# Attention scores and running maxima from two fp32r parts instead of three bf16 parts, two heads in the two row halves of the array

## The diff under test

Q and K are kept as two fp32r parts (high and rest), stacked to 48 rows; heads 0 and 1 of a quad lie on partitions 0 to 63, heads 2 and 3 on partitions 64 to 127. A score matmul has 50 rows (48 and two rows of the maxima), and the two matmuls of a pair go to the two halves of the array's rows. A unit is now two heads wide: two banks, reduced by one VectorE instruction of 2 x 512 (68 units a quad, four in a quad of each of "off" reduced in two instructions). The ring `fill` has two slots of two banks where it had three of one bank. The transposes of the maxima and of the outputs pass through the same ring, where they had a bank of their own. Scores stay in three banks, one wait for a pair. GpSimd no longer makes parts of the maxima. The projection makes two parts (one copy, one subtraction) where it made three (two copies, two subtractions). The order of a quad is a fixed string: S a pair of scores, F a unit, W a weighing, R a read-out, O a transpose of outputs, M one of maxima.

```diff
-EPS_ROWS = 96
-MROWS = 3
-KROWS = EPS_ROWS + MROWS
+def group_units(g):
+    units = [("diag", g, hp) for hp in range(2)] + [("off", g, hp) for hp in range(2)] + [("off2", g)]
+    return units + [("full", g, t4, hp, part) for part in range(g) for t4 in range(4) for hp in range(2)]
+SB = 3
+SLOTS_F = 2
+QROWS = 16 * 3
+KROWS = QROWS + 2
+ORDER = "SFSFSFSWSFSWRFSFSWSOFSWSFWSFWFRSFSFSWSFFSWFSWSFOSWSFFSWSFSFSWSFSFWSFWRSFFSWSFFSWSFWSFOSWSFSFSFWSFWSMFSFSFSWFMSWSFFSWSFSFSWSFWSFWRSFFSWSFFSWSFSFSOSWFSFWFSWSFMSWSFFSWSFSFFSWSFFSWFSWSFFSWSFFSWSFFSWSFSWSM"
...
-                        nc.scalar.copy(parts[:, i % RS, 0], pj[:, i % RS]).then_inc(part1, 1)
-                        if i:
-                            copy_part2(b, i - 1)
+                        nc.scalar.copy(parts[:, i % RS, 0], pj[:, i % RS]).then_inc(part1, 1)
...
-        Q = sb("Q", [P, 2, NC, QH, CH], BF16)
-        K = sb("K", [P, 2, NC, QH, CH], BF16)
+        Q = sb("Q", [P, 2, NC, 2, CH], F32R)
+        K = sb("K", [P, 2, NC, 2, CH], F32R)
-        fill = ps("fill", [P, FB, CH], F32)
+        fill = ps("fill", [P, SLOTS_F, 2, CH], F32)
-        turn = ps("turn", [P, CH], F32)
...
+                def reduce_unit(n, slot, unit):
+                    dve.wait_ge(slot_filled, n + 1)
+                    kind, g = unit[:2]
+                    both = fill[:, slot]
+                    if kind == "full":
+                        t4, hp, part = unit[2:]
+                        last = nc.vector.tensor_reduce(maxima[:, g, :, hp, t4, part], both, AXX, ALU.max)
...
+                    last.then_inc(slot_taken, 1)
...
+                def fill_unit(n, slot, pr, par, unit):
+                    at_least(pe, slot_taken, n - 1)
...
+                    if kind == "full":
+                        t4, hp, part = unit[2:]
+                        for a in range(2):
+                            last = mm(out[:, a], q[a][:, g, hp, t4 * P:(t4 + 1) * P], k[a][:, part, hp], start=True, stop=True)
+                    elif kind == "diag":
+                        hp = unit[2]
+                        for a in range(2):
+                            mm(out[:, a], identb[:], maskb.rearrange("p t k -> p (t k)"), start=True, stop=False, skip_group_check=True)
+                        for t4 in range(4):
+                            block = slice(t4 * P, (t4 + 1) * P)
+                            for a in range(2):
+                                last = mm(out[:, a, block], q[a][:, g, hp, block], k[a][:, g, hp, block],
+                                          start=False, stop=t4 == 3, skip_group_check=True)
...
+                def score(q, pr, par, s, hp):
...
+                    n = s * QH + 2 * hp
+                    at_least(pe, probs_ready, pair_read_before(q, par, n, SB, NS * QH))
+                    for a in range(2):
+                        r0 = 64 * a
+                        last = mm(scores[:, bank(n + a, par, SB, NS * QH), c0:CH],
+                                  K[r0:r0 + KROWS, par, kt // 4, hp, kt % 4 * P:(kt % 4 + 1) * P],
+                                  Q[r0:r0 + KROWS, par, qc, hp, c0:CH], start=True, stop=True)
+                    last.then_inc(scores_ready, 1)
```

More of the change, by code:

```diff
@@ L76 @@
 STEPS = steps_of_quad()
 NS = len(STEPS)
[L78 to L81, removed]
-LAG = 2
[L85 to L167, removed]
@@ L170 @@
[L170 to L173, removed]
+SB = 3
+NP = 4
+SLOTS_F = 2
+GROUP_ORDER = (3, 0, 1, 2)
+FULL_SLOTS, OFF_SLOT, DIAG_SLOT, MAX_SLOTS = 3, 3, 4, 5
+QROWS = 16 * 3
+KROWS = QROWS + 2
+LAG = 2
+ORDER = "SFSFSFSWSFSWRFSFSWSOFSWSFWSFWFRSFSFSWSFFSWFSWSFOSWSFFSWSFSFSWSFSFWSFWRSFFSWSFFSWSFWSFOSWSFSFSFWSFWSMFSFSFSWFMSWSFFSWSFSFSWSFWSFWRSFFSWSFFSWSFSFSOSWFSFWFSWSFMSWSFFSWSFSFFSWSFFSWFSWSFFSWSFFSWSFFSWSFSWSM"
@@ new lines, with prologue @@
+PROLOGUE_M_LAG = 2
+def prologue():
+    out, due = [], []
+    for g in range(NC - 1):
+        for i, u in enumerate(group_units(g)):
+            out.append(("F", u, i == len(group_units(g)) - 1))
+            due = [(d - 1, m) for d, m in due]
+            if due and due[0][0] == 0:
+                out.append(("M", due.pop(0)[1], None))
+        due.append((PROLOGUE_M_LAG, g))
+    return out + [("M", m, None) for _, m in due]
+PROLOGUE = prologue()
+P0 = len(PROLOGUE)
+USES = sum(t in "FMO" for t in ORDER)
@@ new lines, with quad_list @@
+assert USES % 2 == 0 and P0 % 2 == 0
+def quad_list(kind):
+    fills = [(u, i == len(group_units(g)) - 1) for g in GROUP_ORDER for i, u in enumerate(group_units(g))]
+    out, at, n = [], dict.fromkeys("SWFMOR", 0), 0
+    for t in ORDER:
+        i = at[t]
+        at[t] += 1
+        back = (t == "W" and i < LAG) or (t in "RO" and i == 0)
+        nxt = (t == "F" and fills[i][0][1] != NC - 1) or (t == "M" and i > 0)
+        x = {"S": (i // 2, i % 2), "W": (i - LAG) % NS, "F": fills[i % len(fills)],
+             "M": GROUP_ORDER[i % NC], "O": (i - 1) % NC, "R": (i - 1) % NC}[t]
+        if (kind == "first" and back) or (kind == "last" and nxt) or (kind == "tail" and not back):
+            continue
+        out.append((t, x, back, nxt, n if t in "FMO" else None))
+        n += t in "FMO"
+    if kind == "first":
+        out = [(t, x, k, y, u + 1 if u is not None else u) for t, x, k, y, u in out]
+    if kind == "tail":
+        used = len([1 for e in quad_list("last") if e[4] is not None])
+        out = [(t, x, k, y, u + used - USES if u is not None else u) for t, x, k, y, u in out]
+    return out
@@ L176, in bank, with use_of, slot_of, pair_read_before @@
+LISTS = {kind: quad_list(kind) for kind in ("first", "middle", "last", "tail")}
+def use_of(kind, tok, x):
+    return next(e[4] for e in LISTS[kind] if e[0] == tok and (e[1] if tok != "F" else e[1][0]) == x)
+def slot_of(u):
+    return (P0 - 1 + u) % SLOTS_F
 def bank(i, par, banks, per):
     return (i + par * per) % banks
[L181 to L186, removed]
+def pair_read_before(q, par, i, banks, per):
+    def past(j):
+        if j >= banks:
+            return j - banks + 1
+        return max(m for m in range(per) if bank(m, 1 - par, banks, per) == bank(j, par, banks, per)) + 1 - per
+    return q * per + max(past(i), past(i + 1))
@@ L253, in build_project @@
         RS = 4
-        parts = sb("parts", [P, RS, 3, CH], BF16)
-        rest = sb("rest", [P, RS, CH], F32)
+        parts = sb("parts", [P, RS, 2, CH], F32R)
         vst = sb("vst", [P, 2, NC, 4, QH * VW], F32)
@@ L502, in loop_quads, with number @@
+        ROWS_SENT = 16 * 4
+        QK_SENT = 16 * 8
+        LAST_USE = P0 - 1 + USES * NQ
+        def number(q, u):
+            return q * USES + (P0 - 1 + u)
         def loop_quads(eng, body):
-            body(0, 0, True)
-            body(0, 1, True)
+            body(0, 0, LISTS["first"])
+            body(0, 1, LISTS["middle"])
             with eng.Fori(1, NQ // 2 - 1) as i:
-                body(i, 0, True)
-                body(i, 1, True)
-            body(NQ // 2 - 1, 0, True)
-            body(NQ // 2 - 1, 1, False)
@@ L512, in events_of @@
-        def events_of(q, more):
-            first = isinstance(q, int) and q == 0
-            return [e for e in EVENTS if not (first and e[0].endswith("_prev"))
-                    and (more or not for_next(e))]
-        def for_next(e):
-            kind, x = e
-            return (kind == "unit" and UNITS[x][0] < NC - 1) or (kind in ("finish", "turn_max", "take_max") and x < NC - 1)
-        def split(kind):
-            return (kind[:-5], 1) if kind.endswith("_prev") else (kind, 0)
+                body(i, 0, LISTS["middle"])
@@ L527, in columns @@
+                body(i, 1, LISTS["middle"])
+            body(NQ // 2 - 1, 0, LISTS["middle"])
+            body(NQ // 2 - 1, 1, LISTS["last"])
+            body(NQ // 2, 0, LISTS["tail"])
         def columns(s):
@@ L555, in body, with rows @@
-                def body(pr, par, more):
+                def rows(par, g, taken):
+                    sp.wait_ge(slot_taken, taken)
+                    for a in range(2):
+                        for r in range(2):
+                            at = 64 * a + QROWS + r
+                            sp.dma_start(Q[at:at + 1, par, g].rearrange("o h s -> o (h s)").bitcast(F32),
+                                         mparts[8 * a:8 * a + 8, g, r].bitcast(F32)).then_inc(rows_in[par][g], 16)
+                def body(pr, par, todo):
@@ L556, in body @@
                     q = pr * 2 + par
-                    if more:
-                        at_least(sp, scores_ready, q * NS * QH)
+                    if todo is LISTS["tail"]:
+                        return
+                    if todo is not LISTS["last"]:
+                        at_least(sp, scores_ready, q * NS * 2)
                         load(q + 1, 1 - par)
@@ L561, in body @@
                         load_v(q + 1, 1 - par)
-                    rows(q, par, [NC - 1])
+                    kind = "last" if todo is LISTS["last"] else "first" if todo is LISTS["first"] else "middle"
```

(130 more changed lines are left out.)

263 lines of the change are left out of this document (97 added, 166 removed).

## The computation

```python
x = L0_attn_x                                        # (4, 2048, 256) float32
qkv = jnp.einsum('bsd,ndh->bnsh', layernorm(x), W_qkv)
q, k, v = jnp.split(qkv, 3, axis=-1)                 # 16 heads of 16
attn = jnp.einsum('bnqh,bnkh->bnqk', q, k) * 0.25
attn = softmax(attn + causal_mask)
out = jnp.einsum('bnqk,bnkh->bnqh', attn, v).reshape(B, -1, S)
x = x + jnp.einsum('bds,nhd->bsd', out, W_out)
x = x + moe(layernorm(x))
```

## The kernel as it stood

| What | Before |
|---|---|
| Median of 3 runs | 3682.65 us (3681.87 to 3687.23) |
| Profiled execution, span | 3681.2 us |
| TensorE matmul busy | 3375.9 us (92%) |
| VectorE busy | 2302.6 us (63%) |
| ScalarE busy | 1846.3 us (50%) |
| Reduction of `fill` (VectorE), 2240 | 1387.4 us |
| Exponentials (ScalarE), 2560 | 1169.5 us |
| `fill` matmuls, 2560 | 828.1 us |
| `scores` matmuls, 2560 | 749.2 us |

### Its profile

The page is one execution under the profiler, slowest core; times in us unless marked ns, Lnnn a source line. Parts: engine busy times, 40 slices in busy tenths (PEclk is TensorE's granted clock), DMA queues, the critical chain, the costliest instruction groups (busy, mean ns, idle before and its releaser), DMA issues. The chain is left out here.

```text
span 3681.2 us, 65173 instructions
## 1 busy us (share of the span) xinstructions
PE 3375.9 (92%) x20570; PEld 2006.1 (54%) x20570; DVE 2302.6 (63%) x4417; ACT 1846.3 (50%) x3838; POOL 710.6 (19%) x834
## 2 busy tenths in 40 slices
PE   6869999999999999999999559999999999999980
PEld 4543333333333333333333248888888888888870
DVE  5648888888788888888885683333333333333335
ACT  3534766766666766767677453333333333333320
POOL 0010111111111111111111011414232332424210
PEclk9987999999999999999999859999999999999995
DMA  6662111122111122111110511202111111201008
GB/s 217 195 190 60 50 41 37 54 60 59 48 49 34 49 59 60 47 57 30 45 59 13 217 46 30 69 24 70 46 47 47 47 51 42 72 25 48 29 18 365
DMA packets 93656, 257.94 MB, mean 70 GB/s; under 512 B 20224, under 2 KB 44800, under 8 KB 84736
## 3 DMA queue, kind: packets, MB, share of 16 engines
q1 hardware_dynamic: 75072, 202.17, 17.0%
q0 software_dynamic: 15360, 41.96, 3.6%
q10 hardware_dynamic: 2880, 9.44, 0.6%
HBM read 147.86 MB, written 104.86 MB: 69 GB/s over the span
## 5 line engine op out<-in xcount | busy, mean ns | idle before, releaser
L658 DVE TENSOR_REDUCE maxima<-fill 128x1 f32<-128x512 f32 (+3 forms) x2240 | 1387.4, 669 | 258.8 <-PE fill L725 144.3
L646 ACT ACTIVATE probs<-scores 128x512 f32<-128x512 f32 (+3 forms) x2560 | 1169.5, 541 | 597.5 <-PE scores L768 595.4
L725 PE MATMUL fill<-K,Q 96*128 96x512 bf16 (+3 forms) x2560 | 828.1, 359 | 25.6 <-POOL K L579 19.7
L768 PE MATMUL scores<-Q,K 99*128 99x512 bf16 (+3 forms) x2560 | 749.2, 351 | 37.3 <-ACT probs L646 18.7
L782 PE MATMUL acc<-probs,V 128*32 128x512 f32 (+3 forms) x5120 | 603.1, 543 | 0.4
L1336 DVE TENSOR_TENSOR X<-X,gu 128x512 f32<-128x512 f32 x320 | 220.1, 688 | 562.3 <-ACT X L1298 562.3
L1298 ACT ACTIVATE X<-gu 128x512 f32<-128x512 f32 x320 | 191.3, 598 | 655.6 <-PE gu L1381 655.6
L1381 PE MATMUL gu<-x_hi,w_lo 128*128 128x512 f32 x1280 | 506.5, 396 | 0.0
L1381 PE MATMUL gu<-x_hi,w_hi 128*128 128x512 f32 x1280 | 501.7, 392 | 4.5 <-issue 2.4
L1381 PE MATMUL gu<-x_lo,w_hi 128*128 128x512 f32 x1280 | 505.1, 395 | 0.4 <-issue 0.4
L725 PEld LDWEIGHTS fill<-K,Q 96*128 96x128 bf16 x2560 | 249.9, 98 | 417.9 <-DVE maxima L658 284.0
(11 more groups left out here) (164 smaller groups left out, 2895.7 us busy)
## 6 DMA issues: line engine op xcount, KB each, us to landing
vstore<-vst SPq DMA_DIRECT2D x16, 1024.0 KB, 4.0
V<-vstore SPq DMA_DIRECT2D x16, 1024.0 KB, 17.0
yrows<-zeros SPq DMA_DIRECT2D x16, 1024.0 KB, 4.1
y_again<-yrows SPq DMA_DIRECT2D x16, 1024.0 KB, 27.1
qparts<-parts SPq DMA_DIRECT2D x64, 192.0 KB, 2.7
kparts<-parts SPq DMA_DIRECT2D x64, 192.0 KB, 2.7
Q<-qparts SPq DMA_DIRECT2D x64, 192.0 KB
K<-kparts SPq DMA_DIRECT2D x64, 192.0 KB
```

What stands on the lines that cost most here:

```text
L646: nc.scalar.activation(probs[:, s % NP, h, c0:CH], scores[:, bank(s * QH + h, par, SB, NS * QH), c0:CH], ACT.Exp, scale=SCALE).then_inc(pr ...
L658: nc.vector.tensor_reduce(maxima[:, g, h:h + n, t4, part], fill[:, bank(i, par, FB, NU), 0:n * w].rearrange("p (h w) -> p h w", w=w), AXX, ...
L725: last = mm(fill[:, bank(i, par, FB, NU), at:at + w], Q[0:EPS_ROWS, par, g, h, t4 * P:(t4 + 1) * P], K[0:EPS_ROWS, par, part, h, 0:w], sta ...
L768: mm(scores[:, bank(n, par, SB, NS * QH), c0:CH], K[0:KROWS, par, kt // 4, h, kt % 4 * P:(kt % 4 + 1) * P], Q[0:KROWS, par, qc, h, c0:CH], ...
```

## Expected

It took VectorE to bound a quad: 89 us plus 8 of waits is 97, 12 less than before, times 16 = 190 us, with about 5 us from the projection; 3490 us, 8 in 10 between 3385 and 3610.

## Timing with the edit

The edit cost 1.3% of the run time.

The changed kernel takes 3733.11 us (median of 4 runs, 3721.11 to 3738.3) against 3682.81 before (median of 4 runs): a ratio of 1.0131, 95% interval 1.0108 to 1.0153. It is slower by 1.3%, outside the range forecast.

The account below looks back on a forecast made before the run.

Parts of the forecast that it names:

- The row halves run side by side, so TensorE's need falls from 109 to 79 us a quad: Attention: score and unit matmuls, 30 us each a quad, both halve, weighing untouched; TensorE needs about 109 - 30 = 79 us.
- VectorE then sets the pace, at 89 us a quad: Attention: VectorE, 92.7 us a quad, saves about 4 us by 76 instructions instead of 140, and bounds the quad at 89.
- 8 us of waits a quad from the coarser handoffs: Attention: two ring slots shared with transposes, and score pairs on three banks, add 8 us of waits, making 97 a quad.
- The strongest way to the other side: TensorE, now waiting more, is granted less than 0.99, 3780 us: Attention: fp32r halves do not overlap or TensorE's clock falls; its work stays about 109 us plus waits; chance of slower 0.09.
- The projection gains about 5 us: Projection: a copy and a subtraction a group dropped, but TensorE and transfers hold it and writes grow a third; about 5 us.

## Looking back

### Why the prediction was wrong

The forecast was 3490 us (3385 to 3610), faster with a chance of 0.88; measured were 3733.11, slower by 1.3%. Below, chunk times are the distances between ScalarE's read-outs of `acc`; full clock is a granted clock of 1.00, half clock 0.50, and the trace has no other level.

**The main cause of the slower time: scores are handed over in pairs.** Both score matmuls of a pair wait until ScalarE has left two of three banks, and ScalarE sees neither head until both are done. With this handoff alone undone, each head waiting for its own bank and handed over by itself, and the fp32r parts, the row halves, the wide units and the fixed order kept, the kernel took 3662.06 us: 71 less than the changed kernel, and 0.64% less than the kernel before (ratio 0.9936, 0.9913 to 0.9959). Two profiles side by side (spans 3736.5 and 3660.7) say how. At full clock a quad fell from 102.2 to 100.5 us, 24 us over 14 quads. The other 42 us of those 14 quads (1536.1 against 1470.4 us) go with the time at half clock, which fell from 256 to 123 us. The last quad fell from 116.9 to 99.9 us, its granted clock rising from 0.71 to 0.88. The first quad ended 6.8 us later, of which 4.5 lie ahead of attention. At a single step the handoff costs next to nothing at full clock: in the last quad a full step takes 2.62 us with pairs and 2.61 with heads singly (2.40 in the kernel before). The waits of TensorE's weight loads for ScalarE, from 700 to 1900 us (total, times, longest), are the sign to look for; the changed kernel:

```profile
PEld scores L735 <- ACT probs L593: 414.9, 661, 1.7
```

and the kernel before:

```profile
PEld scores L768 <- ACT probs L646: 175.5, 407, 1.0
```

and with heads handed singly:

```profile
PEld scores L742 <- ACT probs L600: 343.0, 567, 1.7
```

Much of the time that the halves freed on TensorE came back as waits in its own order, some 38 us a quad against 16 (414.9 and 175.5 us in 1200 us, about 11 quads); handing heads singly takes back a third of the increase. (Waiting for one bank and signalling each head were undone together; what each is worth was not told apart.) That such waits bring the clock down is read from the order of events, and one run bears it out: with an extra matmul put into the wait of every pair, the clock no longer fell at quad ends inside the loop. The Trainium skill, "TensorE: Matmul & The Clock Gate", section "A second HAM failure mode: psum-queue depth-cycling", describes small idle times between groups of matmuls that make the clock go back and forth; the trace agrees, with 20.5 us at 0.50 behind a quad's end after records that had thinned to 8.86 of 10 us.

**"The row halves run side by side, so TensorE's need falls from 109 to 79 us a quad."** Side by side they do run: in the timeline below a pair of scores ends at 847.84 us and the pair of a unit at 848.07, 0.23 us for two matmuls of 512 columns, where one took 0.22. That the need falls by 30 us, and TensorE drops off the path, is the step that failed. A quad at full clock fell by 4.4 us only, and TensorE still sets the larger part of its pace: 17.6 us of extra matmuls a quad, issued where TensorE waited, lengthened it by 10.7, and 4.7 us of weighing taken out of chunk 3 shortened that chunk by 2.9. Some 60% of what TensorE is given or spared shows either way. One reason stands in the timeline of the changed kernel:

```profile
847.34 0.19 PEld L735 LDWEIGHTS scores<-Q,K 50*128 50x128 f32 x2 [0.84 <-ACT probs L593]
847.34 0.50 PE L735 MATMUL scores<-Q,K 50*128 50x512 f32 x2
847.44 0.19 PEld L691 LDWEIGHTS fill<-K,Q 48*128 48x128 f32 x2
847.67 0.40 PE L691 MATMUL fill<-K,Q 48*128 48x512 f32 x2
```

A pair that had to wait takes 0.50 us, and the unit behind it starts 0.33 us after it. In the kernel before, a matmul that had to wait took 0.39, and the next one started 0.22 us after it:

```profile
1101.70 0.10 PEld L725 LDWEIGHTS fill<-K,Q 96*128 96x128 bf16 x1 [0.84 <-DVE maxima L658]
1101.71 0.39 PE L725 MATMUL fill<-K,Q 96*128 96x512 bf16 x1
...
1101.93 0.49 PE L768 MATMUL scores<-Q,K 99*128 99x256 bf16 x3
```

Behind a wait the loads of weights stand in sight, and by shape such a load takes 199 ns, that of the bf16 parts took 98:

```profile
L735 PEld LDWEIGHTS scores<-Q,K 50*128 50x128 f32 x1730 | 175.1, 199 | 457.6 <-ACT probs L593 414.9 <-issue 39.9
```

and before:

```profile
L768 PEld LDWEIGHTS scores<-Q,K 99*128 99x128 bf16 x1752 | 158.2, 98 | 290.7 <-ACT probs L646 175.5 <-issue 30.9
```

At 0.1 us for each of the 661 waits in 1200 us that is, as an estimate, 6 us a quad of the 30 that were to be freed; no run isolates it. The Trainium skill, "TensorE: Matmul & The Clock Gate", section "Weight-path perf modes", has the fast load of weights for types other than FP32 only, about twice as fast as measured there; it does not name fp32r, but the two rows fit.

**"VectorE then sets the pace, at 89 us a quad."** Wrong. With the reductions of the 48 full units cut to half their columns, 25 us a quad less for VectorE, the chunks at full clock stayed at 7.3, 19.4, 30.6 and 44.7 us (7.4, 19.4, 30.6 and 44.8 in the changed kernel). ScalarE does not set it either: with 9.4 us of exponentials taken out of chunk 3, it fell by 1.5.

**"8 us of waits a quad from the coarser handoffs."** The place was right and the size not too small: handing heads singly gave back 1.7 us a quad at full clock, and 4.7 us a quad over the 14 with what the clock gave (1536.1 against 1470.4 us). What failed is the base, VectorE's 89 us, and that a wait had no price in the clock, which in the last quad goes with 17 us. The other coarser handoff, two ring slots, was not tried by itself; it does not show where TensorE waits, since the largest group of waits of units' weight loads for VectorE, from 700 to 1900 us, is smaller in the changed kernel:

```profile
PEld fill L691 <- DVE maxima L609: 54.0, 106, 0.8
```

than in the kernel before:

```profile
PEld fill L725 <- DVE maxima L658: 178.4, 233, 0.8
```

**"The strongest way to the other side: TensorE, now waiting more, is granted less than 0.99, 3780 us."** The part on the clock is what came (0.91 from 1000 to 1400 us); that the halves do not overlap is refuted. The figure does not follow from the forecast's own 8 us of waits a quad, which would give some 3805 us. Its chance of 0.09 was too small: the forecast itself had TensorE idle for a fifth of a quad, and so should have priced the half clock in every quad.

**"The projection gains about 5 us."** The first quad ended 23 us later instead. The projection itself gained nothing to be seen: what follows it begins at 250.69 us, and began at 247.86 (in profiles of kernels with the same projection it begins anywhere from 249.8 to 255.2). Then Q and K are loaded only when GpSimd has written ones into rows of K, in 13.9 us; in the kernel before, such a write of 13.75 us ran beside the loads. The write and the first load of the changed kernel in the timeline:

```profile
250.69 13.90 POOL L535 MEMSET K<- 32x8192 f32 x2 [244.90 <-POOLq L249]
...
264.62 0.84 SPq L485 DMA_DIRECT2D Q<-qparts  x1
```

and the first loads of the kernel before:

```profile
247.86 2.42 SPq L538 DMA_DIRECT2D Q<-qparts  x3
```

With the ones written in two steps by two engines the first quad ended 8.0 us earlier. The rest of the 23 was not taken apart; TensorE is at half clock there for 102 us from 248.7 us on, in the kernel before for 20.5 and 47.8 us.

What stays open: why the clock falls less when heads are handed singly. That it does is measured; an extra full matmul ahead of the pairs at quad ends, meant to hold the clock there, cut the time at half clock in the 14 quads from 256 to 181 us and left the time of the kernel where it was (3736.5 us). Open too is how the rest of the 30 us a quad that TensorE was to lose divides between its waits for ScalarE and its loads of weights.

### What to carry to other kernels

Packing two matmuls side by side gained little here, because the stream waits: 4.4 us a quad at full clock, where TensorE's need was to fall by 30. If the pair also becomes one handoff, it needs two buffers free at once; with three buffers that cost 71 us of the kernel. So try packing for the array while waiting and signalling per matmul. When a change takes work from the engine that sets the pace, price its granted clock as well: here 18 us a quad at half clock (256 us in 14) went with the loss of all that the change had won at full clock.

### What was not expected of the hardware

The half clock stands on while TensorE works without much pause: in the changed kernel it stood for 10 to 31 us at a time, with a few shorter, while TensorE's records filled 9.5 to 10 of 10 us, where before it stood for 3 to 10 us around a loop end. More TensorE work did not shorten it: with one extra matmul a pair it was 20 to 68 us around loop ends. And taking work out of an engine that does not set the pace can still move the time: half the reduction left every chunk at full clock as it was, and the kernel took 3713.9 us instead of 3733.1. Of the 22 us between the two profiles, 9.8 lie in the 14 quads, with 226 us at half clock instead of 256, and 7.8 in the last quad, with a granted clock of 0.80 instead of 0.71; the 4.4 of the first quad were not taken apart.
